# An attention stage's order of work: bank users, low parts and choice rounds moved, spread DMAs merged

## What was changed

- Each unit's list of bank users has a third part, which TensorE runs ahead of the scores; `F mT` is there now. `A xT` runs behind the transposes of the probabilities, `A k1` behind the product with the values.
- `A v` and `A vm` stand in unit 3 ahead of `F sel` (the transposed choice); before, `F sel` and `A vm` were in unit 3 and `A v` in unit 4.
- ScalarE empties all banks of unit 3 behind the exponential.
- VectorE makes the low parts of `A q` and `A k0` in unit 2 (was 1) and of `A k1` in unit 3 (was 2). The choice does one round in unit 0 and three in unit 1 (was two in unit 0, two in unit 2). The residual and the variance of the chunk before stand inside unit 6, behind its two maxima (was ahead of it).
- Queries and keys are each stored as four rows of parts in DRAM (was three and two), so one DMA spreads 32 partitions (was two of 16).
- 6 fill matmuls in a body (was 13).
- SyncE stores a chunk ahead of the next load; GpSimd adds the bias ahead of the low part of the output.

```diff
@@ -66,19 +66,19 @@
 
 
 SLOTS = [
-    (["F mT", "A xT"], ["A xS"]),
-    (["A q", "A k0"], []),
-    (["A k1"], []),
-    (["F sel", "A vm"], []),
-    (["A v"], []),
-    (["F aT"], ["F y"]),
-    ([], []),
-    ([], ["F x1T"]),
+    (["F mT"], ["A xT"], ["A xS"]),
+    ([], ["A q", "A k0"], []),
+    ([], [], ["A k1"]),
+    ([], ["A v", "A vm"], ["F sel"]),
+    ([], [], []),
+    ([], ["F aT"], ["F y"]),
+    ([], [], []),
+    ([], [], ["F x1T"]),
 ]
 
 
-FILL = (0, 0, 1, 2, 1, 0, 4, 2)
-FILL_FIRST = (0, 0, 0, 0, 0, 0, 0, 3)
+FILL = (0, 0, 0, 0, 0, 0, 2, 0)
+FILL_FIRST = (0, 0, 0, 0, 0, 0, 0, 4)
 
 
 class Plan:
@@ -254,38 +254,37 @@
             def spread_queries_and_keys(c):
 
                 m, par = c + 1, (c + 1) % 2
-                wait(sp, q_spread, 128 * m)
-                wait(sp, k_spread, 128 * m)
+                wait(sp, q_spread, 64 * m)
+                wait(sp, k_spread, 64 * m)
 
                 def store_part(rows, parts, number, done):
                     sp.dma_start(rows[par, :, number].rearrange("j r n -> r j n"), parts[:].rearrange("p b l -> p (b l)")).then_inc(done, 16)
 
-                def spread_parts(tile, rows, first, copy, done):
+                def spread_parts(tile, rows, done):
                     for j in range(4):
-                        row = 32 * j + 2 * HD * copy
-                        block = rows[par, j, first:first + 2]
-                        sp.dma_start(tile[row:row + 2 * HD, par].rearrange("p t b l -> p (t b l)"),
-                                     block.rearrange("a (d t) n -> (a d) (t n)", t=4)).then_inc(done, 16)
+                        sp.dma_start(tile[32 * j:32 * j + 32, par].rearrange("p t b l -> p (t b l)"),
+                                     rows[par, j].rearrange("a (d t) n -> (a d) (t n)", t=4)).then_inc(done, 16)
 
                 sp.wait_ge(hi_made, 3 * m + 1)
                 store_part(k.q_parts, qhi, 0, q_stored)
-                store_part(k.q_parts, qhi, 2, q_stored)
+                store_part(k.q_parts, qhi, 3, q_stored)
                 b, n = spare_bank(c, "A q")
                 sp.wait_ge(emptied[b], n)
                 store_part(k.q_parts, qlo, 1, q_stored)
-                wait(sp, scored, UNITS * c)
-                sp.wait_ge(q_stored, 48 * m + 48)
-                spread_parts(QS, k.q_parts, 0, 0, q_spread)
+                store_part(k.q_parts, qlo, 2, q_stored)
                 sp.wait_ge(hi_made, 3 * m + 3)
                 store_part(k.k_parts, khi, 0, k_stored)
+                store_part(k.k_parts, khi, 2, k_stored)
                 for name in ("A k0", "A k1"):
                     b, n = spare_bank(c, name)
                     sp.wait_ge(emptied[b], n)
                 store_part(k.k_parts, klo, 1, k_stored)
-                spread_parts(QS, k.q_parts, 1, 1, q_spread)
-                sp.wait_ge(k_stored, 32 * m + 32)
-                spread_parts(KS, k.k_parts, 0, 0, k_spread)
-                spread_parts(KS, k.k_parts, 0, 1, k_spread)
+                store_part(k.k_parts, klo, 3, k_stored)
+                wait(sp, scored, UNITS * c)
+                sp.wait_ge(q_stored, 64 * m + 64)
+                spread_parts(QS, k.q_parts, q_spread)
+                sp.wait_ge(k_stored, 64 * m + 64)
+                spread_parts(KS, k.k_parts, k_spread)
                 b, n = spare_bank(c, "A vm")
                 sp.wait_ge(emptied[b], n)
                 sp.dma_start(k.vm_rows[par], vmean[:]).then_inc(vm_stored, 16)
@@ -305,11 +304,11 @@
                     spread_queries_and_keys(c)
                 if 0 <= c + 1 < len(pieces):
                     stage_weights(c + 1)
+                if c >= 1:
+                    store(c - 1)
                 if c + 3 < NCH:
                     sp.wait_ge(xb_made, c + 2)
                     load(c + 3, (c + 3) % 2)
-                if c >= 1:
-                    store(c - 1)
             sp.wait_ge(x1_kept, 16 * NCH)
 
         @block.gpsimd
@@ -334,10 +333,6 @@
                     pool.tensor_tensor(rstd[:], vare[:], k.minus_half[:, 0:TC, :], ALU.pow).then_inc(rstd_made, 1)
                     pool.wait_ge(rstd_made, c)
                     pool.tensor_tensor(shift[:], nmean[:], rstd[:], ALU.mult).then_inc(shift_made, 1)
-                    pool.wait_ge(hi_kept, c)
-                    chunk = bass.ds((c - 1) * CW, CW)
-                    pool.tensor_tensor(XTl[:, chunk], x1T[:], XTh[:, chunk].bitcast(F32), ALU.subtract
-                                       ).then_inc(lo_kept, 1)
                 if prepare:
 
 
@@ -346,6 +341,11 @@
                     pool.wait_ge(emptied[b], m)
                     bias = bof[:].rearrange("p (a d) -> p a d", a=1).to_broadcast([P, TC, D])
                     pool.tensor_tensor(xb[:, n], xin[:, n], bias, ALU.add).then_inc(xb_made, 1)
+                if finish:
+                    pool.wait_ge(hi_kept, c)
+                    chunk = bass.ds((c - 1) * CW, CW)
+                    pool.tensor_tensor(XTl[:, chunk], x1T[:], XTh[:, chunk].bitcast(F32), ALU.subtract
+                                       ).then_inc(lo_kept, 1)
                 if c + 1 < len(pieces):
 
                     name, i, size = pieces[c + 1]
@@ -480,6 +480,9 @@
                     last.then_inc(weighed, 1)
 
                 for u in range(UNITS):
+                    first, early, late = (ATTENTION.now(u, prepare, finish, part) for part in SLOTS[u])
+                    for name in first:
+                        item(name)
                     if scores and FILL_FIRST[u]:
                         fill(u, FILL_FIRST[u])
                     if scores and u + 1 < UNITS:
@@ -488,7 +491,6 @@
                         score(c + 1, 0, nxt)
                     if (scores and u >= 1) or (u == 0 and finish):
                         turn(u)
-                    early, late = (ATTENTION.now(u, prepare, finish, part) for part in SLOTS[u])
                     for name in early:
                         item(name)
 
@@ -519,8 +521,8 @@
                         act.copy(xT[:, :, L:KW], bank[:, 0:BC * SELW].rearrange("p (b s) -> p b s", s=SELW)
                                  ).then_inc(emptied[b], 1)
                     elif name == "A q":
-                        wait(act, q_stored, 48 * (c + 1))
-                        wait(act, k_stored, 32 * (c + 1))
+                        wait(act, q_stored, 64 * (c + 1))
+                        wait(act, k_stored, 64 * (c + 1))
                         act.activation(qhi[:], bank[:].rearrange("p (b l) -> p b l", l=L), ACT.Identity,
                                        bias=bqs[:, 0:1]).then_inc(hi_made, 1)
                     elif name in ("A k0", "A k1"):
@@ -563,7 +565,9 @@
                         act.wait_ge(turned, g)
                         wait(act, weighed, g - 2)
                         act.copy(PT[:, (u - 1) % 2], psP[:]).then_inc(turned_kept, 1)
-                    early, late = (ATTENTION.now(u, prepare, finish, part) for part in SLOTS[u])
+                    _, early, late = (ATTENTION.now(u, prepare, finish, part) for part in SLOTS[u])
+                    if u == 3:
+                        early, late = [], early + late
                     for name in early:
                         item(name)
                     if scores:
@@ -617,13 +621,15 @@
             def body(c, par, scores, prepare, finish):
                 nxt = prv = 1 - par
 
-                def unit(u):
+                def unit(u, between=None):
                     s = psS[u % 2][:, :, 0:4 * SW].rearrange("p j (t k) -> p j t k", t=4)
                     dve.wait_ge(scored, UNITS * c + u + 1)
                     nm = nmax[:, u % 2].rearrange("p (j t a) -> p j t a", j=2, a=1)
                     sm = smax[:, u % 2].rearrange("p (j t a) -> p j t a", j=2, a=1)
                     own.add(dve.tensor_reduce(nm[:, :, :, 0], s[:, :, :, 0:L], X_AXIS, ALU.max, negate=True))
                     own.add(dve.tensor_reduce(sm[:, :, :, 0], s[:, :, :, L:L + NS], X_AXIS, ALU.max))
+                    if between is not None:
+                        between()
                     own.settle()
                     wait(dve, turned, UNITS * c + u - 1)
                     pr = PR[:, u % 2].rearrange("p (j t) l -> p j t l", j=2)
@@ -709,22 +715,25 @@
                     tt(nmean[:], mv[:, :, 0:1], k.minus_one[:], ALU.mult).then_inc(var_made, 1)
                     tt(vare[:], mv[:, :, 1:2], k.eps[:], ALU.add).then_inc(var_made, 1)
 
+                def finish_rows():
+                    residual()
+                    variance()
+
                 for u in range(UNITS):
-                    if finish and u == 6:
-                        residual()
-                        variance()
                     if scores:
-                        unit(u)
+                        unit(u, finish_rows if finish and u == 6 else None)
+                    elif finish and u == 6:
+                        finish_rows()
                     if finish and u == 0:
```

(20 more changed lines are left out.)

## The computation

```python
Q, K, V = proj(Wq, bq), proj(Wk, bk), proj(Wv, bv)
K_sample = K[:, :, sample_idx, :]
QK_s = jnp.einsum('bhld,bhsd->bhls', Q, K_sample) * scale
M = QK_s.max(axis=-1) - QK_s.mean(axis=-1)
_, top_idx = jax.lax.top_k(M, U)
Q_red = jnp.take_along_axis(Q, top_idx[..., None], axis=2)
scores = jnp.einsum('bhud,bhld->bhul', Q_red, K) * scale
attn = jax.nn.softmax(scores, axis=-1)
out_red = jnp.einsum('bhul,bhld->bhud', attn, V)
out = jnp.broadcast_to(V.mean(axis=2, keepdims=True), (Bv, N_HEADS, Lv, HEAD_DIM))
out = out.at[bi, hi, top_idx].set(out_red)
out = out.transpose(0, 2, 1, 3).reshape(Bv, Lv, D_MODEL)
return jnp.einsum('bld,de->ble', out, Wo) + bo
```

## Baseline

| what | value |
|---|---|
| median of 3 runs | 1365.19 us (1362.37 to 1366.26) |
| the profiled execution's own time, its span | 1365.11 us, 1363.3 us |
| TensorE matmul busy | 1198.2 us, 88% |
| VectorE busy | 1013.7 us, 74% |
| ScalarE busy | 711.0 us, 52% |
| DMA, mean over the span | 104 GB/s |
| one body of the attention loop, in the middle of the stage | 32.47 us (between equal instructions of two bodies) |
| TensorE, VectorE, ScalarE busy in a stretch of 32 us of that stage (228 to 260 us) | 28.09, 22.33, 17.20 us, mean granted clock 0.78 |

### Its profile

How to read it: one execution, slowest core, us unless ns; L and a number is a source line. 1 busy time by engine, 2 the same in 40 slices (tenths; PEclk the granted TensorE clock), 3 DMA queues, 4 the chain that set the end, 5 groups by cost and what they waited for, 6 DMA issues and landing times. The chain is left out here.

```text
span 1363.3 us, 26824 instructions
## 1 busy us (share of the span) xinstructions
PE 1198.2 (88%) x9330; PEld 896.4 (66%) x9330; DVE 1013.7 (74%) x2624; ACT 711.0 (52%) x1378; POOL 461.0 (34%) x421
## 2 busy tenths in 40 slices
PE   2788888888888888399999999999977999999996
PEld 1566666665655666277777777777755877777774
DVE  1566776777777767378888888888855888988896
ACT  1445555555555554245555555555544566666654
POOL 1001221111111111156656665666551233323332
PEclk8777777778788878599999999999997999999998
DMA  3434344444444441143333333423205544445451
GB/s 85 110 85 96 96 96 101 102 108 96 100 102 108 102 94 35 47 141 95 117 107 116 94 120 104 117 93 120 97 30 128 140 136 134 137 132 138 133 137 33
DMA packets 116405, 141.84 MB, mean 104 GB/s; under 512 B 33072, under 2 KB 69808, under 8 KB 116272
## 3 DMA queue, kind: packets, MB, share of 16 engines
q1 hardware_dynamic: 116272, 140.14, 38.9%
HBM read 113.80 MB, written 26.28 MB: 103 GB/s over the span
## 5 line engine op out<-in xcount | busy, mean ns | idle before, releaser
L895 POOL TENSOR_TENSOR hl<-hg,hh 128x512 fp32r<-128x512 f32 x176 | 235.8, 1350 | 173.1 <-ACT hh L993 172.4
L993 ACT CAST hh<-hg 128x512 fp32r<-128x512 f32 x256 | 158.3, 618 | 182.9 <-DVE hg L1060 182.8
L1060 DVE SCALAR_TENSOR_TENSOR hg<-psH,gs 128x512 f32<-128x512 f32 x256 | 175.1, 685 | 57.5 <-PE psH L957 50.8
L565 ACT COPY PT<-psP 128x512 f32<-128x512 f32 x128 | 74.6, 583 | 139.7 <-PE psP L462 139.7
L1343 ACT ACTIVATE sg<-psgate 128x512 f32<-128x512 f32 x144 | 85.7, 595 | 86.6 <-PE psup L1304 83.2
L334 POOL TENSOR_TENSOR rstd<-vare,minus_half 128x4 f32<-128x4 f32 x16 | 16.3, 1018 | 338.2 <-DVE vare L710 338.2
L1389 DVE TENSOR_TENSOR tu<-sg,cwb 128x512 f32<-128x512 f32 x128 | 93.8, 733 | 42.3 <-issue 24.0
L1283 POOL TENSOR_TENSOR hl<-hg,hh 128x512 fp32r<-128x512 f32 x48 | 66.6, 1387 | 163.0 <-ACT hh L1350 161.1
L955 PE MATMUL psH<-XTh,Winh 128*128 128x512 f32 x256 | 109.9, 429 | 0.0
L462 PE MATMUL psP<-ident,PR 128*128 128x128 f32 x512 | 93.2, 312 | 16.8 <-ACT PR L571 15.0
L476 PEld LDWEIGHTS psO<-VB,PT 128*64 128x64 f32 x2048 | 83.5, 159 | 35.2 <-issue 30.6
(11 more groups left out here) (183 smaller groups left out, 2762.4 us busy)
## 6 DMA issues: line engine op xcount, KB each, us to landing
gs<-gate_rows SPq DMA_DIRECT2D x128, 256.0 KB, 4.1
cwb<-cw_rows SPq DMA_DIRECT2D x256, 128.0 KB, 3.1
KS<-k_parts SPq DMA_DIRECT2D x128, 100.0 KB, 4.4
QS<-q_parts SPq DMA_DIRECT2D x128, 64.0 KB, 2.5
xr<-x_rows SPq DMA_DIRECT2D x32, 256.0 KB, 2.7
xin<-in_x SPq DMA_DIRECT2D x32, 128.0 KB, 3.5
q_parts<-qhi SPq DMA_DIRECT2D x32, 128.0 KB, 2.2
att<-vm_rows SPq DMA_DIRECT2D x32, 128.0 KB, 3.1
```

The lines of the kernel that those rows point to most:

```text
L895: pool.tensor_tensor(hl[:, u % 4], hg[:, u % 4], hh[:, u % 4].bitcast(F32), ALU.subtract).then_inc(lo_made["gpsimd"], 1)
L993: act.copy(hh[:, u % 4], hg[:, u % 4]).then_inc(hi_made, 1)
L1060: stt(hg[:, u % 4], psH[g % HELD][:], 0.0, gs[:, u // 2], ALU.max, ALU.mult).then_inc(gated, 1)
```

## Timing with the edit

Faster: a run takes 8.1% less time than it did.

The kernel takes 1252.28 us (median of 4 runs, 1246.58 to 1260.83) where the one before takes 1363.78 us (4 runs); the ratio is 0.9192, with a 95% interval of 0.9132 to 0.9252. The profiled execution of after took 1246.58 us and spans 1244.8 us.

The account below looks back on a forecast made before the run. No engine was taken as full: VectorE's 6.74 us wait behind TensorE's stall and clock fall held the body. Removing it, less new waits, gives about 27 us, 75 us over 14 bodies, so 1290 us, range 1262 to 1332.

Parts of the forecast that it names:

- the value projection's wait for the choice's bank starts the chain: Attention loop: VectorE frees the choice's bank only behind unit 4, so TensorE stands still 1.72 us; the change removes this.
- the clock would stay up: Attention loop: the estimate assumes 2.4 GHz; if the clock still falls once in a body, half is lost, about 1327 us.
- VectorE's wait for the output projection would shrink from 6.74 to about 1 us: Attention loop body: the projection starts once VectorE has mixed the heads, so its 6.74 us wait becomes about 1 us.
- the fills cost next to nothing: Attention loop body: the seven fill matmuls that go save TensorE no more than idle time.
- new waits of about 1 us would arise at the low parts: Attention loop: low parts now lie behind three choice rounds, so new waits of about 1 us arise there.
- the sum is a body of about 27 us: Attention loop: a body falls from 32.47 to about 27 us, 5.4 us less; 14 such bodies give 75 us.
- the bodies at the ends give little: Attention stage: the shorter bodies at both ends of the loop add little to the 75 us gain.
- a clock resting at 1.2 GHz: Strongest way to slower: whole body at 1.2 GHz, 28.1 us of TensorE work become some 36, about 1400 us; slower 0.07.
- the spread would land close to when it is needed: Attention loop: the spread lands close to when the next chunk's scores need it; no size given.
- the later stages stay as they are: Stages behind the attention stage: untouched by the change.

## Afterwards

### Why the prediction was right in its direction and too small

The measured cause. VectorE, which does the same work as before, no longer waits: it was idle 9.67 us of a body of 32.47 us and is idle 1.67 us of one of 24.25. Of these 8.0 us, 5.87 went at the output projection (6.74 to 0.87 us), 1.22 at the high part of the queries and 0.80 at the measures. Behind the first lies TensorE, whose long wait ahead of the value projection is gone (1.72 us in the body shown, 2.2 at most between 200 and 400 us of the span; after, its longest wait in that stretch is 1.2 us), so that the clock mostly stays at 2.4 GHz. No single part gives the whole. Putting the values ahead of the choice alone in the kernel before gave 61.7 us. Undoing one part alone in the kernel after cost 54.5 us for the place of the values (1306.74 us), 74.2 us for the units of VectorE's low parts and choice rounds (1326.49 us) and 103.3 us for the merged spread DMAs, split into two of 16 partitions each (1355.58 us). These add up to far more than the 111.5 us gained, because each of the three, when missing, opens a wait of TensorE (1.63, 3.23 and 5.07 us in the bodies read), and each time the clock falls to 1.2 GHz behind it. The parts are conditions that must hold together, not terms of a sum. For the DMAs this holds in the new order: the kernel before issued sixteen of them in a body too, and TensorE didn't wait for the keys there.

- That the value projection's wait for the choice's bank starts the chain: right, and shown both ways, by moving it alone and by moving it back alone (1.63 us of waiting, clock at 0.50, the output projection at 2.08 us again).
- That the clock would stay up: right for 10 of 13 inner bodies of the profiled execution; in the others it falls once and costs 1.7 to 1.9 us. In the one of them that was read no wait of TensorE is longer than 0.45 us, so why the clock falls there stays open.
- That VectorE's wait for the output projection would shrink from 6.74 to about 1 us: right, 0.87 us.
- That the fills cost next to nothing: nearly right; with the 13 fills put back a body is 0.57 us longer, and the time (1257.05 us) is within the spread of the kernel after.
- That new waits of about 1 us would arise at the low parts: wrong, and this is the step that failed. The prediction saw that the low parts now lie behind three rounds of the choice and booked that as a delay, and it gave no term to VectorE's two shorter waits, for the high part of the queries (1.22 us) and for the measures (0.80 us). No new wait came, and both of these went. The later place gives ScalarE time to have the high parts ready: with the low parts and the choice rounds put back together, VectorE waits 1.96 and 1.11 us for them. The wait for the measures has another reason, since it is only 0.26 us in that run; likely it went because TensorE now transposes the measures ahead of the scores, but that was not tried alone.
- That the sum is a body of about 27 us: its own terms, 32.47 less 5.74 plus 1, make 27.7. A body took 24.25 us, or 24.68 on average. Of the 3.5 us between 27.7 and 24.25, 1.0 are the waits that did not come, 2.0 the two that went, 0.1 a little more at the output projection, and the rest small change. In the profiled executions the 14 full bodies took 108.0 us less; 75 were forecast.
- That the bodies at the ends give little: too small by 8 to 9 us. What lies ahead of the first full body (the first preparation and the first scores) became 7.9 us shorter, what lies behind the last one 1.1 us.
- That a clock resting at 1.2 GHz would make a body of 28.1 us of TensorE's work, at a mean clock of 0.78, one of some 36 us: it did not happen, and the estimate was too low. 28.1 us at 0.78 are about 21.9 us at full clock, near the 21.67 us that a body at 1.00 showed, and so about 44 us at 0.50.
- That the spread would land close to when it is needed: right (0.34 us of waiting in an undisturbed body), but the prediction gave the merging of the DMAs no price. Left out of the kernel after, it costs more than any other part.
- That the later stages stay as they are: right, 795.57 and 794.05 us.

Of the 8.22 us that a body lost, about 2.7 are the clock and 5.5 the order of the work: with the old order and matmuls that nobody reads in TensorE's two waits, ahead of the transposed choice and of the value projection, a body whose clock stayed at 1.00 took 29.74 us (this kernel took 1334.12 us, for the clock held in only four of 13 bodies). What was not tried is the low parts without the choice rounds, SyncE's order of stores and spreads, and the smaller moves alone (the measures ahead of the scores, ScalarE's order in unit 3, the residual inside unit 6, the order of GpSimd and of SyncE's store and load).

### What to carry to other kernels

In a loop whose engines hand small pieces to each other, look for the work that needs a buffer and not the data of its neighbour, and put it ahead of the neighbour whose release is late. Place a consumer one stage behind its producer rather than right behind it: VectorE's low parts cost no wait when they came a unit later, behind more rounds of the choice. When one wait goes, check what lands next at the same engine, here the DMAs' issue time, for a reordering that leaves it in place can lose nearly all it gained. Price every wait of the engine that will become the bound, the short ones too: the forecast left out two that made up 2 of the 8 us.

### What the runs showed of the hardware

- In the spreads, the time that SyncE takes to issue went with the number of DMAs, not with their rows: four of 32 partitions took 1.94 us for the queries and 1.82 for the keys (0.49 and 0.46 each), eight of 16 partitions 3.78 and 5.71 us (0.47 and 0.71 each), for the same bytes. Why the eight for the keys took longer each was not looked into.
- A wait of 1.6 us, in a stretch of 3 us with 1.37 us busy, was followed by a granted clock of 0.50 (1.2 GHz), and so was one of 5.07 us. The output projection's eight matmuls took 2.08 us at 0.50 and 1.13 us at 1.00. The Trainium skill, page "TensorE: Matmul & The Clock Gate", section "HAM oscillation — how this bites in real kernels", describes a matmul loop that waits for a DMA in each round and so starts each round throttled. The run with the DMAs split agrees in the body read, where the wait of 5.07 us is for a DMA. The wait of 1.6 us is for a bank that VectorE frees, a case which that section does not describe. Long waits are not the only condition: in one body of after the clock fell to 0.50 with no wait of TensorE longer than 0.45 us ahead of it, and no run here shows why.
- What a fall costs is less than the time it lasts suggests. Windows of TensorE in the slower body of after:

```profile
202.00:205.00 3.00, 2.60 (x24) 0.58 1.03 256
205.00:208.00 3.00, 3.00 (x31) 0.50 0.61 131
208.00:211.00 3.00, 2.90 (x26) 0.78 0.17 50
```

  That makes an estimate of 6.8 us at half clock, if the rest of each window was at full (0.84, 1.00 and 0.44 of 3 us); the body was 1.84 us longer (26.09 and 24.25). The Trainium skill, page "TensorE: Matmul & The Clock Gate", section "Terms", puts the penalty at the throttled time multiplied by the share of pulses withheld, which would be, as an estimate, 3.4 us here; the measurement decides, and TensorE was not the only bound in that body.
